# Attention with state-space layers and experts on one core: the third part of the weighted sums moves from step 3 to step 4 in group 0

**Profiler page.** The page is one execution under the profiler, slowest core; times in us unless marked ns, Lnnn a source line. Parts: engine busy times, 40 slices in busy tenths (PEclk is TensorE's granted clock), DMA queues, the critical chain, the costliest instruction groups (busy, mean ns, idle before and its releaser), DMA issues. The chain is left out here.

```text
span 1593.4 us, 32964 instructions
## 1 busy us (share of the span) xinstructions
PE 1401.1 (88%) x10474; PEld 877.3 (55%) x10506; DVE 1234.0 (77%) x3600; ACT 922.3 (58%) x1837; POOL 880.6 (55%) x1325
## 2 busy tenths in 40 slices
PE   0379899999999999999984998999997998999997
PEld 0355344444444443344432448888895447888885
DVE  7985787787777778887763776888886785888886
ACT  8863666666666777666663664444443664444442
POOL 0021444444444445444331788888873688888873
PEclk9999999999999999999996998999997998999998
DMA  3020122211111211111104000000001000000001
GB/s 126 0 77 7 49 55 55 54 47 53 47 39 48 53 53 50 40 50 49 48 9 129 27 28 1 2 1 1 1 15 34 7 1 1 2 1 1 2 8 47
DMA packets 70320, 52.54 MB, mean 33 GB/s; under 512 B 10049, under 2 KB 68673, under 8 KB 69826
## 3 DMA queue, kind: packets, MB, share of 16 engines
q1 hardware_dynamic: 70210, 51.18, 11.6%
HBM read 17.06 MB, written 8.39 MB: 16 GB/s over the span
## 5 line engine op out<-in xcount | busy, mean ns | idle before, releaser
L749 ACT ACTIVATE p_sb<-tile_ps 128x1024 f32<-128x1024 f32 x320 | 326.9, 1022 | 145.6 <-PE tile_ps L1259 145.6
L580 POOL TENSOR_SCALAR_AFFINE_SELECT p_sb<-p_sb 128x256 f32<-128x256 f32 (+1 forms) x448 | 192.3, 445 | 344.1 <-ACT p_sb L749 341.8
L1021 DVE CUSTOM_DVE_ANT_0 fill_ps<-fill_ps,mask_bf 128x512 f32<-128x512 f32 (+1 forms) x512 | 308.8, 647 | 42.2 <-PE fill_ps L1224 40.9
L1959 PE MATMUL z_ps<-fold,dft 128*128 128x128 f32 x1536 | 190.4, 283 | 15.1 <-POOL fold L1554 15.1
L1276 PE MATMUL o_ps<-p_sb,v_aug 128*32 128x512 f32 (+3 forms) x2048 | 193.2, 451 | 1.1 <-POOL p_sb L580 1.1
L1959 PEld LDWEIGHTS z_ps<-fold,dft 128*128 128x128 f32 x1536 | 184.5, 199 | 17.2 <-POOL fold L1554 13.5
L1015 DVE TENSOR_REDUCE mx<-fill_ps 128x4 f32<-128x1024 f32 (+1 forms) x128 | 122.0, 954 | 32.2 <-PE fill_ps L1229 29.3
L1561 POOL TENSOR_TENSOR yb<-yT,bias_y 128x512 f32<-128x512 f32 x64 | 84.7, 1323 | 111.3 <-DVE yT L1846 111.3
L1259 PE MATMUL tile_ps<-qs,ks 64*128 64x512 bf16 (+3 forms) x1024 | 125.9, 304 | 21.7 <-ACT p_sb L749 18.5
L1224 PE MATMUL fill_ps<-ks,qs 62*128 62x512 bf16 (+3 forms) x1024 | 134.2, 299 | 5.5 <-DMA ks<-parts 3.8
L1973 PE MATMUL w_ps<-wout,yg 128*128 128x256 f32 x512 | 133.6, 406 | 0.1
(11 more groups left out here) (207 smaller groups left out, 2879.7 us busy)
## 6 DMA issues: line engine op xcount, KB each, us to landing
qs<-parts SPq DMA_DIRECT2D x96, 128.0 KB, 2.5
ks<-parts SPq DMA_DIRECT2D x96, 128.0 KB, 2.5
x_sb<-in_x SPq DMA_DIRECT2D x16, 256.0 KB, 2.8
x_scratch<-x SPq DMA_DIRECT2D x16, 256.0 KB, 2.3
qs<-mrow SPq DMA_DIRECT2D x128, 4.0 KB
xin<-x_scratch SPq DMA_DIRECT2D x16, 128.0 KB, 2.2
xin<-x_scratch SPq DMA_DIRECT2D x32, 64.0 KB, 2.1
out<-res SPq DMA_DIRECT2D x16, 128.0 KB, 1.9
```

Of the source, the lines that this page charges most:

```text
L580: last = nc.gpsimd.affine_select(out=blk, in_=blk, compare_op=ALU.is_ge, fill=0.0, base=0, pattern=[[0, 4 if i == 4 else 2], [way, P]], ch ...
L749: nc.scalar.activation(p_sb[:, k % 2, i], tile_ps[:, :, :], ACT.Exp).then_inc(exped, 1)
L1021: last = nc.vector.tensor_tensor_reduce(src, src, mask_bf[:, qb % 2, S - width:S], 1.0, LOWEST, ALU.add, ALU.max, mx[:, g % 2, 2 * b + pr, ...
L1959: last = mm(z_ps[cur][:, col * P:(col + 1) * P], dft[:, block_, :], src, start=i == 0, stop=i == len(terms) - 1)
```

**Starting point.**

| what | value |
|---|---|
| device time, median of 3 runs (lowest, highest) | 1593.98 us (1592.72, 1594.37) |
| profiled execution: its own time, its span | 1595.14 us, 1593.4 us |
| TensorE matmul busy | 1401.1 us, 88% |
| VectorE busy | 1234.0 us, 77% |
| ScalarE busy | 922.3 us, 58% |
| GpSimd busy | 880.6 us, 55% |
| mean granted TensorE clock, share of full speed | 0.968 |

**Reference program.**

```python
x  = L0_attn_x                                   # (16, 512, 128)
xn = _layernorm(x)
x  = x + attn(xn, W_qkv, W_o) + ffn(xn, W1, b1, W2, b2)
xn = _layernorm(x)
x  = x + s4d(xn, ...) + experts(xn, ...)

def attn(x, W_qkv, W_o):                         # h = 16 heads, hd = 8
    q, k, v = split(x @ W_qkv.T)                 # each (b, h, s, hd)
    scores = einsum('bhqd,bhkd->bhqk', q, k) * hd ** -0.5 - slopes * rel
    scores = where(causal_mask, finfo.min, scores)
    weights = softmax(scores)
    out = einsum('bhqk,bhkd->bhqd', weights, v)  # the weighted sums
    return out.reshape(b, s, d) @ W_o.T
```

**Change tried.** In group 0 the entry for key block 2 of the weighted sums leaves step 3 and stands ahead of that of key block 3 in step 4. The list `v` becomes one list for each of the five steps; the other groups keep their order. All engines read the same list, but only TensorE acts on a `pv` entry.

```diff
             b = [("tile", t) for t in range(TILES)] if exp else []
-            v = [("pv", kb) for kb in range(C)] if pv else []
+            v = [[("pv", kb)] if pv else [] for kb in range(C)] + [[]]
+            if g == 0:
+
+                v[2], v[3] = [], v[2] + v[3]
             m = [[], [], [], [], []]
...
             for i in range(5):
 
-                steps += b[i:i + 1] + f[i:i + 1] + v[i:i + 1] + m[i]
+                steps += b[i:i + 1] + f[i:i + 1] + v[i] + m[i]
             return steps + f[5:]
```

**After the run.** About level: a run takes 0.27% less time than it did.

| | before | after |
|---|---|---|
| device time, median of 8 runs (lowest, highest) | 1594.04 us (1592.57, 1597.27) | 1588.22 us (1587.33, 1591.40) |
| ratio to before, 95% interval | | 0.9973 [0.9964, 0.9982] |
| span of the profiled execution | 1593.4 us | 1586.4 us |
| TensorE matmul busy | 1401.1 us | 1396.7 us |
| mean granted TensorE clock | 0.968 | 0.971 |

The ratio stands for 4.3 us (0.0027 x 1594), with 2.9 to 5.7 us as its interval; the medians lie 5.8 us apart. The change makes the kernel faster, by 0.27%.

A forecast was written before the change was run, and what follows sets the result against it. TensorE, mostly busy in this stretch, was taken as tied to ScalarE by its order of work. 14 slots x 0.25 us = 3.5 us off 1593.98 gave about 1590.5 us, range 1588.3 to 1593.2 us.

The forecast's parts named there:

- ScalarE's chain behind the projection: Group 0: ScalarE takes the projection's result, then runs tile 3's exponential, for which TensorE waits 0.84 us before tile 4.
- the third part is free behind tile 3: Group 0: 0.64 us of weighted sum moves behind tile 3, where TensorE idled; sums end near 445.9, ahead of tile 4.
- The gain of a slot: Group 0: projection starts 0.25 us earlier, limited by the copy of the transposed input; the chain behind moves up as one.
- the release of the projection: Group 0: about 0.1 us after the transposed input's copy ends at 443.20, so the projection starts near 443.3, not 443.56.
- The idle times in the forecast: Group 0: the 0.84 us wait becomes about 0.2, about 0.25 us new idling precedes the projection; net 0.25 us.
- 14 slots gain and the last two do not: Group 0: 14 of 17 slots gain, 3.5 us in all; in the last two the move only swaps idle times.
- nothing behind group 0 takes the gain back: After group 0: nothing has a clock of its own to undo the gain; transfers are short and early there.
- The forecast's rival: Later weighted sums delay their copy and transposes, or group 1 starts no earlier: about 1594.0 us; within 0.2%, chance 0.39.

**Why the prediction was right, and which of its terms was off.**

The main cause of the 0.27% is that the query projection of the next batch starts 0.31 us earlier in group 0 and that the tile behind it moves up with it, in 14 slots. 14 slots of 0.30 us are 4.2 us; measured by the ratio are 4.3 us [2.9, 5.7], where 3.5 us were forecast. Tiles are counted from 0 here: tile 3 is scored in step 4, tile 4 in step 5. The change's own median, 1588.22 us, lies just under the forecast's 1588.3 to 1593.2 us; the ratio applied to 1593.98 us gives 1589.7 us, within it.

- That ScalarE's chain behind the projection sets the start of tile 4: right. With the third part of the weighted sums done both in its old and in its new place, the extra matmuls changed nothing (ratio 0.9996 [0.9987, 1.0005]) and tile 4 stood at 3.87 us behind tile 2, as before.
- That the third part is free behind tile 3: right, shown by the same run. It has to stand there: with the projection put ahead of it, but the third part left ahead of tile 3, the projection was 0.31 us earlier as in the change, yet tile 3 came 0.27 us later and the kernel took 1593.88 us against 1593.19 us, ratio 1.0009 [0.9999, 1.0018].
- The gain of a slot, forecast as 0.25 us: this term was mis-sized; it is 0.30 us. The forecast gave the release of the projection about 0.1 us behind the copy of the transposed input. The copy ended at 440.12 + 0.60 = 440.72 and the projection began at 440.77, so the release took 0.05 us. That is the whole of the missing 0.05 us, and 14 times it 0.7 us. The forecast of 3.5 us in all was too small by that. The trace before had shown as much: the exponential of tile 3 ended at 445.29 + 1.02 = 446.31 and tile 4 began at 446.37, 0.06 us later.
- The idle times in the forecast did not agree with its own gain: 0.84 us to about 0.2 us ahead of tile 4 and 0.25 us new ahead of the projection would be 0.39 us less idling, not 0.25. Measured were 0.41 and 0.20 us. The forecast summed two runs of weighted sums, 0.64 and 0.43 us, where the two together took 0.86 us because they overlap. This did not enter the forecast time, which went by starts.
- That 14 slots gain and the last two do not: right. With the change in the 14 slots alone the kernel took 1589.51 us, ratio 0.9978 [0.9969, 0.9988]. In the very last slot tile 4 stood 3.02 us behind tile 2 in that kernel and 3.03 us with the move made there too; the waits ahead of tiles 3 and 4 were 0.55 and 0.77 us without the move and 1.12 and 0.33 us with it.
- That nothing behind group 0 takes the gain back: right for the loop, where each slot keeps its 0.30 us. The forecast's rival, that the later end of the weighted sums delays their copy, did not come true: in the traces ScalarE's copy stood 4.22 us behind tile 2 before (446.72 - 442.50) and 3.91 us after (443.93 - 440.02). In the last slot with a projection, from about 750 to 780 us, the profile after lost some 0.5 us: a wait for the row maxima was 0.60 us against 0.48, and a wait for a transfer of the stacked keys 0.71 us against 0.32. The forecast had no term for this stretch, and it is not shown that the change causes the loss. In the same stretch the kernel with the change in the 14 slots alone lost 0.2 us, the one with the projection ahead of a third part left in step 3 lost 0.4 us though it had gained nothing, and the one with the third part done twice gained 0.5 us. What sets those waits was not tried.
- The medians of before and after are 5.8 us apart, 1.6 us more than 14 slots explain. The second block is the same code in all kernels. From its first transposes to the end of the span it took 732.8 us before and 731.0 us after, and in four other variants of the first block, faster and slower ones, between 731.0 and 732.7 us. So the 1.8 us that it gained in the one profile after the change lies within what it varies by itself; whether the change moves it by some tenths of a us was not tried.

The third part stood ahead of the projection only by the program's order; neither needs the other's result. The Trainium skill, page "TensorE: Matmul & The Clock Gate", section "Step-by-step: what each phase is for", says that weight loads can be pulled ahead while "the MATMULs themselves stay in program order". The traces agree: the projection moved only where the program's order moved it, from 1.06 to 0.75 us behind tile 2.

The Trainium skill, page "Perfetto Trace Analysis", section "Optimization Strategy", advises to find the gaps on the contended engine, see which semaphore ends them, and make that dependency start sooner. The runs here bear it out in both directions: done in group 0 it gave 0.30 us a slot; the same move in group 1, where VectorE's subtraction ends the wait and the work behind it started 1.49 us behind tile 2 as before, cost 0.43 us a slot (1600.06 us against 1593.19 us, ratio 1.0048 [1.0033, 1.0062]).

**What to carry to other kernels.**

In a fixed order, move work from ahead of the instruction that feeds another engine to behind the next one that the other engine also needs, into the wait for that engine. The gain is how much earlier the feeding instruction can start, bounded by its own inputs (0.31 us here, not the 0.57 to 0.64 us of the work moved), and it is lost when the moved work stands between the two, as the run with the third part ahead of tile 3 showed. Where the instruction behind the moved work is held by something else, nothing is gained, and where the new place has no wait to fill, the move is a loss (in group 1 that place had room for 0.16 us of the 0.43 us moved); a run that does the work in both places tells for little whether the new place is free.

**What the runs showed of the hardware.**

TensorE's granted clock fell for a few microseconds at places that differ from one execution to another, with the program's work there unchanged by the change. Two windows in the view by windows (us, then busy time and instructions of TensorE's matmuls, its weight loads, VectorE, ScalarE and GpSimd, the granted clock, the share of the DMA engines, GB/s), first before the change:

```profile
160.00:170.00 10.00, 8.93 (x73) 5.48 (x74) 5.89 (x16) 5.60 (x8) 4.64 (x9) 1.00 0.31 81
260.00:270.00 10.00, 8.69 (x78) 3.71 (x78) 8.18 (x28) 6.98 (x11) 5.21 (x10) 0.90 0.41 108
```

and then after it:

```profile
160.00:170.00 10.00, 9.33 (x69) 5.47 (x70) 4.70 (x15) 5.04 (x6) 4.00 (x8) 0.83 0.30 80
260.00:270.00 10.00, 8.78 (x87) 4.24 (x89) 8.64 (x31) 7.17 (x12) 5.33 (x11) 1.00 0.41 108
```

The same place near 267 us in TensorE's timeline, before and then after:

```profile
267.59 0.39 PE L1224 MATMUL fill_ps<-ks,qs 62*128 62x512 bf16 x2 [1.28 <-DMA ks<-parts]
267.91 1.83 PE L1276 MATMUL o_ps<-p_sb,v_aug 128*32 128x512 f32 x8
```

```profile
267.86 0.39 PE L1227 MATMUL fill_ps<-ks,qs 62*128 62x512 bf16 x2 [1.19 <-DMA ks<-parts]
268.18 1.07 PE L1279 MATMUL o_ps<-p_sb,v_aug 128*32 128x512 f32 x8
```

In the profile before, the clock went from 2.4 to 1.2 GHz behind a wait of 1.28 us for a transfer, and eight matmuls of the weighted sums took 1.83 us (the granted clock was 0.50 from 269.6 to 271.0 us); in the profile after, it stayed at full speed behind a wait of 1.19 us and they took 1.07 us, but it had been low before, 0.50 to 0.51 from 161 to 164 us. The length of the wait ahead does not decide it here: at 160.1 us both profiles have a wait of 1.43 us for an exponential, and only the one after has the low clock behind it. By the starts of the row-maximum transposes, read between the two traces, the fall near 162 us put the profile after 1.2 us behind, and the one near 267 us, which it did not have, gave it 1.6 us (1.9 us less one slot's 0.30). So one such fall moves a single profile by 1 to 2 us that belong to neither version, as much as three to seven slots of the change are worth, while the shift of those starts from slot to slot repeated within 0.03 us in the same traces.
